# Two window loads on GpSimd's queue, a normalised tile on GpSimd, half-tile normalisation, and a weight split moved on eight cores

**Profiler page.** The page is one execution under the profiler, slowest core; times in us unless marked ns, Lnnn a source line. Parts: engine busy times, 40 slices in busy tenths (PEclk is TensorE's granted clock), DMA queues, the critical chain, the costliest instruction groups (busy, mean ns, idle before and its releaser), DMA issues.

```text
span 539.7 us, 7801 instructions; the slowest of 8 cores (530.1 to 539.7 us)
## 1 busy us (share of the span) xinstructions
PE 486.3 (90%) x2667; PEld 418.6 (78%) x2667; DVE 328.9 (61%) x726; ACT 227.1 (42%) x398; POOL 204.8 (38%) x326
## 2 busy tenths in 40 slices
PE   0199999888999997999989999987999998989996
PEld 0165899787588886888879999987678886989996
DVE  4682469894532465977854567898442254566774
ACT  0330443473330043466754543364431024487763
POOL 7420056684051037726680033568033004233320
PEclk9988999999999998779987999999999999699998
DMA  7841640920100148546782110000110017447652
GB/s 178 230 137 43 193 149 0 225 49 23 43 16 22 62 112 258 152 125 186 207 256 74 39 40 1 0 2 1 42 40 5 0 40 209 99 144 216 173 147 78
DMA packets 41409, 54.20 MB, mean 100 GB/s; under 512 B 9489, under 2 KB 28109, under 8 KB 41371
## 3 DMA queue, kind: packets, MB, share of 16 engines
q1 hardware_dynamic: 30411, 34.62, 22.1%
q0 software_dynamic: 5760, 10.61, 8.2%
q10 hardware_dynamic: 5200, 8.48, 5.4%
HBM read 40.29 MB, written 11.72 MB: 96 GB/s over the span
## 4 chain that ended last, share of the span: by engine, by line
PE 67%; DVE 15%; DMA 6%; POOL 5%; ACT 4%; issue 3%; SPq 1%; POOLq 0%; DVEq 0%; ACTq 0%
PE psum L1683 65%; DMA reg_a<-grid_scratch 2%; DVE reg_a_r L1480 1%; POOL reg_y L776 1%; DVE reg_f_r L1562 1%; DVE reg_y L1404 1%; DMA xin<-in_x 1%; DVE reg_f_r L440 1%; ACT reg_a L902 1%; PE psum L1886 1%; DVE reg_a L1420 1%; DVE reg_m_r L1480 1%; POOL reg_m L747 1%; DVE x_r L1446 1%; DVE reg_y L1429 1%
## 5 line engine op out<-in xcount | busy, mean ns | idle before, releaser
L481 POOL DMA_DIRECT2D reg_a<-grid_scratch x90 | 54.4, 607 | 144.8 <-DVE reg_f_r L1562 77.2
L1562 DVE TENSOR_TENSOR reg_f_r<-reg_a,reg_f_r 117x512 fp32r<-117x512 f32 x90 | 64.0, 711 | 46.4 <-ACT reg_f_r L902 46.2
L1113 ACT ACTIVATE reg_y<-psum 128x512 f32<-128x512 f32 x90 | 53.7, 597 | 71.8 <-PE psum L1683 71.7
L1683 PEld LDWEIGHTS psum<-op_dn,reg_y 128*128 128x128 f32 x512 | 74.6, 211 | 7.2 <-DVE reg_y L1597 1.1
L1683 PE MATMUL psum<-reg_f_r,op_up 119*128 119x512 f32 x192 | 67.3, 462 | 7.8 <-DVE reg_f_r L1562 7.6
L1683 PE MATMUL psum<-op_dn,reg_y 128*128 128x117 f32 (+5 forms) x512 | 73.9, 292 | 0.0
L902 ACT ACTIVATE reg_f_r<-reg_a 117x512 fp32r<-117x512 f32 (+1 forms) x102 | 63.8, 625 | 15.2 <-DMA reg_a<-grid_scratch 7.7
L1683 PE MATMUL psum<-reg_a_r,reg_f_r 128*128 128x392 f32 x264 | 64.2, 343 | 3.9 <-DVE reg_a_r L1480 2.3
L1683 PEld LDWEIGHTS psum<-reg_a_r,reg_f_r 128*128 128x128 f32 x264 | 47.6, 188 | 5.2 <-issue 4.5
L804 POOL TENSOR_TENSOR reg_a<-reg_a 128x512 f32<-128x512 f32 x16 | 23.8, 1509 | 61.9 <-ACT reg_a L902 58.6
L1683 PEld LDWEIGHTS psum<-reg_f_r,op_up 119*128 119x128 f32 x192 | 35.5, 213 | 14.2 <-DVE reg_f_r L1562 9.3
(11 more groups left out here) (206 smaller groups left out, 956.4 us busy)
## 6 DMA issues: line engine op xcount, KB each, us to landing
reg_a<-grid_scratch SPq DMA_DIRECT2D x64, 117.0 KB
reg_a<-grid_scratch POOLq DMA_DIRECT2D x64, 117.0 KB, 3.8
xin<-in_x SPq DMA_DIRECT2D x8, 512.0 KB, 6.4
grid_scratch<-reg_a SPq DMA_DIRECT2D x32, 128.0 KB, 3.0
out<-x SPq DMA_DIRECT2D x16, 256.0 KB
reg_a<-grid_scratch POOLq DMA_DIRECT2D x26, 110.0 KB, 3.1
reg_a<-grid_scratch SPq DMA_DIRECT2D x26, 110.0 KB
reg_a<-in_x_turned SPq DMA_DIRECT2D x2, 1024.0 KB, 7.4
```

Of the source, the lines that this page charges most:

```text
L481: eng.dma_start(raw[0:rows * cols_, g % RAW, CELL * j:CELL * j + CELL], bass.AP(tensor=grid_dram.tensor, offset=cell(pair, k0, l0), ap=ste ...
L1113: act.activation(ypt[:, s % RING, :], psum[:, 6 + s % 2, :], ACT.Prelu, alpha=SLOPE).then_inc(leaky_ready, 1)
L1562: dve.tensor_tensor(win_lo[0:WIN_N, s % 2, :], raw[0:WIN_N, (STEPS * b + s) % RAW, :], win_hi[0:WIN_N, s % 2, :].bitcast(F32), ALU.subtrac ...
L1683: return pe.matmul(out_, lhsT, rhs, start=start, stop=stop, **kw)
```

**Timings so far.**

| | us |
|---|---|
| median of 3 runs | 536.41 |
| lowest, highest | 535.82, 541.27 |
| the profiled execution | 541.39 |
| its span (slowest core) | 539.7 |
| spans of the eight cores | 530.1 to 539.7 |
| TensorE busy | 486.3 (90%) |
| VectorE busy | 328.9 (61%) |
| ScalarE busy | 227.1 (42%) |
| GpSimd busy | 204.8 (38%) |

**Reference program.**

```python
# x: (16, 512, 32, 32); _gn = group norm, 32 groups
x = x + _L0(_gn(x))     # attention layer, below
x = x + _L1(_gn(x))     # up-sample, bias, leaky ReLU * sqrt(2), clip, down-sample

# _L0: N = 1024 tokens, 8 heads of 64, 49 agents
q, k, v = x_flat @ q_w.T, ...
a = relu(batch_norm(depthwise_3x3(adaptive_avg_pool(x, 7))))   # "taps"
a = pointwise_1x1(a)                                           # agents
agg    = softmax(a @ k.T * scale) @ v
enh    = softmax(q @ a.T * scale) @ agg
x_out  = enh @ proj_w.T + proj_b
out    = relu(x_out @ enh1_w.T + enh1_b) @ enh2_w.T + enh2_b + x_out

# _L1: separable 12-tap filters
y = upfirdn(x, up_filter, up=2) + bias
y = clip(where(y >= 0, y, 0.2 * y) * sqrt(2), -256, 256)
y = upfirdn(y, down_filter, down=2)
```

**Patch.**

- Both windows of steps 2 and 3 of each image are loaded by GpSimd's queue; SyncE's queue skips these steps. `loads_of` counts what a slot of the ring has received on either queue.
- The normalised tile 2 of `x2n` is made by GpSimd, ahead of its step 15 (`X2N_POOL_AT` 7 plus `LEAD` 8), where ScalarE made it at step 9.
- The next image's `xn` is normalised in eight half tiles (steps 18, 20, ... 32), where it was four whole tiles (steps 26, 28, 30, 32).
- The pointwise product over the tap sums moves from step 32 to 34, and `TURN_AT` from 41 to 42.
- `enh2_w` is loaded into the low part of `w_2T_hl`, not into `reg_a`, and is split in place in the first image's `h1` stage, by ScalarE (high part) and VectorE (low part). Before, ScalarE and GpSimd split it between attention tiles, and the second half of the first image's `xT` was loaded only after that. TensorE's wait for the split moves to the first output tile.
- GpSimd centres tiles 4 to 7 of `xT` one or two tiles of `q_norm` earlier.

```diff
-LAST_BN_AT, STAT1_AT, NORM1_AT, X2N_AT, TURN1_AT = 1, 2, 3, (9, 10), 11
+LAST_BN_AT, STAT1_AT, NORM1_AT, X2N_AT, X2N_POOL_AT, TURN1_AT = 1, 2, 3, (9, 10), 7, 11
+POOL_BOTH = (2, 3)
+def loads_of(g, pool):
+    both = [k % STEPS in POOL_BOTH for k in range(g % RAW, g + 1, RAW)]
+    return len(both) + sum(both) if pool else len(both) - sum(both)
-W2_AT = (3, 4)
+W2_AT = (2, 4)
-STAT_AT, NORM_AT, XN_AT = 9, 10, (26, 28, 30, 32)
+STAT_AT, NORM_AT, XN_AT = 9, 10, range(18, 34, 2)
-POOLED_AT, MIX_AT, CONV_AT, PW_AT, TURN_AT = 16, 19, 24, 32, 41
+POOLED_AT, MIX_AT, CONV_AT, PW_AT, TURN_AT = 16, 19, 24, 34, 42
...
-        w_2T_hl = sb("w_2T_hl", [P, 2, CT, C], F32R)
+        w_2T_full, w_2T_hl = overlay("w_2T_hl", [P, 2, CT, C])
+        w2_in = w_2T_full[:, 1]
...
             def load_windows(b, s):                              # SyncE
-                ring_free(sp, b, s)
-                load_window(sp, b, s, 0, raw_load)
+                if s not in POOL_BOTH:
+                    ring_free(sp, b, s)
+                    load_window(sp, b, s, 0, raw_load)
...
-            sp.wait_ge(w_split, 2)
             load_xT(0, range(NT // 2, NT))
...
                 for n in range(NT - 1):                          # GpSimd
                     q_norm(n)
-                    if b == 0 and n in (1, 2):
-                        half = n - 1
-                        ks = slice(CT // 2 * half, CT // 2 * half + CT // 2)
-                        pool.wait_ge(w_high, half + 1)
-                        pool.tensor_tensor(flat(w_2T_hl[:, 1, ks]), flat(w2_in[:, ks]), flat(w_2T_hl[:, 0, ks]).bitcast(F32),
-                                           ALU.subtract).then_inc(w_split, 1)
-                    if 3 <= n < 6:
-                        x_center(n + 1)
-                    if n == 5:
-                        x_center(NT - 1)
+                    if 2 <= n < 2 + NT - CT:
+                        x_center(CT - 2 + n)
...
                         ring_free(pool, b, step)
-                        load_window(pool, b, step, 1, raw_load_pool)
+                        for j in range(step not in POOL_BOTH, 2):
+                            load_window(pool, b, step, j, raw_load_pool)
                     s = step - LEAD
+                    if s == X2N_POOL_AT:
+                        pool.wait_ge(norm1_ready, 2 * b + 2)
+                        pool.wait_ge(turn_made, 2 * BLOCKS * b + BLOCKS)
+                        for half in range(2):
+                            to, of = x2n_part(2, half)
+                            pool.tensor_scalar(to, of, rstd[1][:, 2:3], shift[1][:, 2:3], ALU.mult, ALU.add).then_inc(x2n_ready[2], 1)
...
-            def norm_x(i, t):                                    # ScalarE
+            def norm_x(i, t, half=None):
                 act.wait_ge(norm_ready, i + 1)
-                act.activation(xn[:, t, :], xin[:, t, :], ACT.Identity, scale=rstd[0][:, t:t + 1],
-                               bias=shift[0][:, t:t + 1]).then_inc(xn_ready, 1)
+                cs = slice(0, N) if half is None else slice(HALF * half, HALF * half + HALF)
+                act.activation(xn[:, t, cs], xin[:, t, cs], ACT.Identity, scale=rstd[0][:, t:t + 1],
+                               bias=shift[0][:, t:t + 1]).then_inc(xn_ready, 2 if half is None else 1)
...
-                    if b == 0 and n in W2_AT:                    # ScalarE, attention tiles
-                        act.wait_ge(w2_load, 16)
-                        at = CT // 2 * W2_AT.index(n)
-                        ks = slice(at, at + CT // 2)
-                        copy(flat(w_2T_hl[:, 0, ks]), flat(w2_in[:, ks])).then_inc(w_high, 1)
...
+                    if b == 0 and i in W2_AT:                    # ScalarE, h1 tiles
+                        at = CT // 2 * W2_AT.index(i)
+                        ks = slice(at, at + CT // 2)
+                        act.wait_ge(w2_load, 16)
+                        copy(flat(w_2T_hl[:, 0, ks]), flat(w2_in[:, ks])).then_inc(w_high, 1)
...
-                    for loaded in (raw_load, raw_load_pool):     # win_copy
-                        act.wait_ge(loaded[g % RAW], 16 * (g // RAW + 1))
+                    if loads_of(g, False):
+                        act.wait_ge(raw_load[g % RAW], 16 * loads_of(g, False))
+                    act.wait_ge(raw_load_pool[g % RAW], 16 * loads_of(g, True))
...
-                    if s == X2N_AT[0]:
-                        act.wait_ge(norm1_ready, 2 * b + 2)
-                        act.wait_ge(turn_made, 2 * BLOCKS * b + BLOCKS)
-                        for half in range(2):
-                            x2_norm(2, half)
...
-                            norm_x(b + 1, XN_AT.index(s))
+                            norm_x(b + 1, XN_AT.index(s) // 2, XN_AT.index(s) % 2)
...
                     h1_again(i)                                  # VectorE
+                    if b == 0 and i - 1 in W2_AT:
+                        half = W2_AT.index(i - 1)
+                        ks = slice(CT // 2 * half, CT // 2 * half + CT // 2)
+                        dve.wait_ge(w_high, half + 1)
+                        dve.tensor_tensor(flat(w_2T_hl[:, 1, ks]), flat(w2_in[:, ks]), flat(w_2T_hl[:, 0, ks]).bitcast(F32),
+                                          ALU.subtract).then_inc(w_split, 1)
...
-                    pe.wait_ge(w_split, 2)                       # TensorE, ahead of the values
...
+                    if b == 0 and i == 0:                        # TensorE, first output tile
+                        pe.wait_ge(w_split, 2)
```

More of the change, by code:

```diff
@@ L275, in build @@
         grid_dram = nc.dram_tensor("grid_scratch", (2 * GRID * GRID * CELL,), F32, kind="Internal").ap()
-        pw_in, p1_in, w2_in = [part(k * CT * C, CT, C) for k in (0, 1, 1)]
+        pw_in, p1_in = [part(k * CT * C, CT, C) for k in range(2)]
         reg_y, reg_y_r = overlay("reg_y", [P, 2 * CT * N])
@@ L378, in build @@
         border_zeroed = sem("border_zeroed")
-        x2n_ready = [sem("x2n_ready_act"), sem("x2n_ready_dve")]
+        x2n_ready = [sem("x2n_ready_act"), sem("x2n_ready_dve"), sem("x2n_ready_pool")]
         turn_made, turn_ready = sem("turn_made"), sem("turn_ready")
@@ L922, in x_split @@
                 if n == 0:
-                    act.wait_ge(xn_ready, CT * (i + 1))
+                    act.wait_ge(xn_ready, 2 * CT * (i + 1))
                 if n >= 3:
@@ L1880, in turn_x2 @@
                     half = q // 2
-                    for made in x2n_ready:
-                        pe.wait_ge(made, 4 * b + 2 * pair + half + 1)
+                    pe.wait_ge(x2n_ready[2 if pair else 0], 2 * b + half + 1)
+                    pe.wait_ge(x2n_ready[1], 4 * b + 2 * pair + half + 1)
                     for k in range(2):
@@ L1899, in image @@
                 pe.wait_ge(g_low, 8 * b + 4)
-                pe.wait_ge(xn_ready, CT * (b + 1))
+                pe.wait_ge(xn_ready, 2 * CT * (b + 1))
                 for n in range(NT):
```

**Outcome.** Run time went down by 1.6%.

The changed kernel took 531.73 us (median of 5 runs, 528.72 to 540.22) against 539.41 us for the kernel before (median of 5 runs: the three above and two more beside the changed kernel). The ratio is 0.984, with a 95% interval of 0.980 to 0.988: about 1.6% faster. The comparison leaves out executions that were disturbed on one die; the run at 540.22 is one.

The account below looks back on a forecast made before the run. TensorE was taken to bound the kernel, so only its idle gaps and clock could give time back. Four gaps summed to about 7.5 us, against about 2 us of new costs, with little counted for the clock: 530.5 us, range 523 to 537.5.

Parts of the forecast that it names:

- the loads of steps 2 and 3: Step 2's window: load issued before block stores, TensorE's gap 2.95 to about 1 us; 1.9 us saved, 0.4 in second image.
- the taps: Pointwise product waits 1.27 us for GpSimd's taps; two steps later it should not: 1.3 us saved.
- the clock of the first steps: After step 2's gap, clock 0.77 over 22 us loses about 5 us; several us might return, little counted.
- The tile on GpSimd: Tile 2 leaves ScalarE, where TensorE waits 1.52 us: 1.5 us saved in second image, about 1 us in first.
- fresh gaps: Counted against the gain, with GpSimd's two extra operations beside busy VectorE: gaps elsewhere, about 2 us together.
- The weight split: First attention stage: GpSimd loses 5.7 us splitting weights, 1.5 us counted as saved; the split in h1 hides behind TensorE.

**Why the prediction was right in its total, and wrong in two terms.**

**The main cause.** The kernel got faster mainly because the pointwise product of the second image's agents no longer waits for GpSimd's tap sums, and so runs at 2.4 GHz. In the kernel before, TensorE waited 1.25 to 1.68 us on all eight cores; the product then took 6.3 to 7.0 us instead of 3.68, and the steps behind it ran slow too. With only this move made in the kernel before, the first image's 45 steps went from 98.27 to 92.42 us (the whole change: 92.08), and the kernel's time fell to 0.989 of before, where the whole change has 0.984. With only this move undone in the changed kernel, they took 100.16 us, and the kernel 0.993 of before.

**The total.** 530.5 us was predicted with a range of 523 to 537.5, and 531.73 was measured. The direction held, and the size roughly: a saving of 5.9 us was forecast from 536.41, and 7.7 came, from a median before of 539.41. That the total came so near is in part luck, since the parts did not hold: the loads gave some 2.3 us less than was counted for them, and the taps some 4.5 us more.

**The step that failed: the loads of steps 2 and 3 (1.9 us, and 0.4 in the second image).** With both windows loaded by GpSimd's queue, TensorE's gap ahead of step 2 was to shrink from 2.95 us to about 1. On core 0 it did, to 1.36; but the prediction took core 0's gap as that of the kernel. On six of the other seven cores the gap was 1.35 or 1.36 us already, with no wait for a load in it, and it is that in the changed kernel too. In the second image only two cores of eight had a longer gap there (1.34 and 1.51 us against 0.88 or 0.89). With the loads put back on both queues in the changed kernel the first image's steps took 92.39 us against 92.08, and the kernel was no slower. Late DMAs on single cores had been read as a cost on every core. Nor did the clock of the first steps come back, on which the prediction had counted little: on core 0 it was 0.77 over 22 us, before and after.

**The term that was mis-sized: the taps (1.3 us).** The pointwise product was to stop waiting for GpSimd's tap sums. The wait was counted, at its length, and the clock behind it hardly. The move was worth 5.85 us when done alone. On core 0, from step 33's leaky ReLU to step 36's, the kernel before took 14.6 us (277.22 to 291.84) and the changed one 9.0 (274.93 to 283.95): of the 5.6 us, 1.3 are the wait, 2.6 the product (6.11 us to the next matmul, then 3.50), and 1.7 the steps behind. With the last two of the nine tap sums left out of the kernel before and the product where it was, the first image's steps fell as far (92.16 us), so the wait did it. The prediction saw the mean clock of 0.80 over the 25 us behind the wait, but put the clock at little because a gap of 1 us would remain. That reason fits the gap of the loads; the wait for the taps was to go altogether. By that row a fifth of 25 us, some 5 us of TensorE's work, was lost there (an estimate), which with the 1.3 us is near what came back. In the 14 us that mattered the clock was 0.63, and 1.00 after. The Trainium skill, "TensorE: Matmul & The Clock Gate", in "HAM oscillation — how this bites in real kernels", says that idle gaps between groups of matmuls bring the engine back to half its clock, so that the next group starts slow. The traces agree at this place: the product ran slow, in 5.3 to 7.0 us, on 17 of 17 cores that waited over 1 us right ahead of it (the kernel before, the changed one with the move undone, and one core with two taps less), and took 3.68 to 3.74 us on 30 of the 31 others. But the gaps that this section warns of are longer than any of these, and here the measurement decides.

**The tile on GpSimd (1.5 us in the second image, 1 us in the first).** Half right. TensorE's wait for ScalarE's normalised tile was to go. In the second image's steps the only edits are this tile and the loads, and with the loads back they still took 73.43 us against 75.61 before; so the tile made these 2.2 us. TensorE's gap there was 1.52 to 1.58 us on all eight cores before; in the changed kernel it is 0.19 or 0.20 us on six, and 1.09 and 1.08 on cores 0 and 6. The quickest core of each kernel went from 73.96 to 73.27 us; most of the rest is again the clock. Behind the gap before, four cores of eight ran the next matmuls at half speed, as core 1 did, and four did not, as core 2. Behind one of 0.2 us none did; cores 0 and 6 did, and needed 77 us for these steps. Core 1 and core 2 before, and then core 1 changed:

```profile
472.89 1.52 PE L1683 MATMUL psum<-reg_f_r,op_up 119*128 119x512 f32 x3 [1.53 <-DVE reg_f_r L1562]
474.21 1.89 PE L1683 MATMUL psum<-op_dn,reg_y 128*128 128x72 f32 x8
```

```profile
474.46 0.97 PE L1683 MATMUL psum<-reg_f_r,op_up 119*128 119x512 f32 x3 [1.58 <-DVE reg_f_r L1562]
475.27 1.05 PE L1683 MATMUL psum<-op_dn,reg_y 128*128 128x72 f32 x8
```

```profile
464.43 0.96 PE L1693 MATMUL psum<-reg_f_r,op_up 119*128 119x512 f32 x3 [0.19 <-DVE reg_f_r L1572]
```

In the first image nothing came of it: with only the product moved these steps took 92.42 us, with the whole change 92.08. There TensorE's gap of 0.83 us behind VectorE stayed at 0.83 on core 0, and the one ahead of it, for VectorE's statistics, grew from 0.15 to 1.20 us (1.19 or 1.20 on all eight cores). The prediction had set 2 us against the gain, for GpSimd's operations beside VectorE's and for fresh gaps; no run shows these apart, but this gap and the 1.09 us on core 0 are of that kind.

**The weight split (1.5 us).** Right in mechanism and near in size: the stretch to `h1` took 1.9 us less, the waits for GpSimd's normalised queries (2.3 us on core 0) are gone, and the split in the `h1` stage hides wholly (57.79 us as before). The earlier centring acts in the same stretch; the two were not tried apart. Nor was the half-tile normalisation, for which the prediction has no term: steps 16 to 24, where half tiles are now made too, took 14.96 us instead of 14.43, and steps 24 to 32 took 14.51 instead of 15.15.

**What stays open.** A gap of over 1 us doesn't bring the clock down everywhere. Core 7 of the changed kernel had one of 1.19 us a step ahead of the product, core 7 of the kernel with only the product moved one of 1.58, and both ran the product in 3.68 us. The gap of 1.52 to 1.58 us in the second image stood on all 24 cores of the three traced kernels that kept ScalarE's tile, and the matmuls behind it ran slow on 12. And with two taps less, one core's product ran slow behind a wait of 0.23 us. What decides in such cases isn't shown. With only the move undone the wait for the taps was longer than before, 1.75 to 2.57 us: the last tap sum ended as late as before (18.8 to 19.6 us behind step 24's leaky ReLU, before 18.9 to 19.5), while steps 24 to 32 took 14.51 us instead of 15.15, so TensorE came to the product sooner.

**What to carry to other kernels.**

Price a gap of the bounding engine by what runs behind it: here a wait of 1.3 us cost almost 6, since TensorE then ran for some 10 us at half its clock (an estimate from 0.63 over 14 us on core 0). The granted clock of the few microseconds behind a gap shows it, where a mean over a stage hides it. A gap of 1.5 us elsewhere in the same kernels did so on half of the cores only, so read the rows behind it. Read a gap on all cores before counting it: one that stands on two of eight gives the other six nothing. And moving a consumer two steps later costs a line, if what waits for it has room.

**What the runs showed of the hardware that was not expected.**

TensorE's clock fell behind gaps of no more than 1.25 to 1.68 us, on every core at the same place, and the same 32 matmuls took 6.3 to 7.0 us instead of 3.68. Behind a gap of 1.52 to 1.58 us at another place it fell on 12 of 24 cores.

In the second image VectorE's operations and GpSimd's tile made each other longer. On all eight cores of the changed kernel VectorE's clamp took 1.36 us beside GpSimd's first operation, where it takes 0.42 by itself. Then the cores part. On core 0 VectorE's half tile took 1.66 us (0.81 and 0.88 when ScalarE made the other tile), with GpSimd's two operations in 3.21 us. On six others VectorE's first half took 0.76 or 0.77 us, and GpSimd's two operations took 4.68 to 4.71, as on core 1:

```profile
461.01 4.68 POOL L886 TENSOR_SCALAR reg_a<-x,small 128x512 f32<-128x512 f32 x2 [1.48 <-DVE small L1234]
```

The Trainium skill, "SBUF — State Buffer", in "Who interferes with whom", says that VectorE in a two-port mode and GpSimd share a pair of ports, and that the second one blocks for the whole instruction. These rows fit a block of either engine by the other, but not to the end of the instruction: on core 0 VectorE's operation ended 0.45 us after GpSimd's, less than the 0.81 that it takes by itself. On cores 0 and 6 the tile on GpSimd so took away only part of TensorE's wait (on core 0 1.52 to 1.09 us), and on the other six most of it.
